# Cross-attention on Trainium2: plain fp32 projections, stacks cleared by VectorE, an early table, twelve warm-ups, and the second group's stacking held back

## The chip, the cores and the metric

The kernel runs on the eight cores of one Trainium2 chip, one batch element on each core, with no traffic between cores. The metric is the device time of the slowest core in microseconds (us), from the start of the program to its end. The traces cover the span from the first to the last instruction of each core, which is a little shorter than the device time.

## The reference

One cross-attention layer with a residual and a layer norm, all in fp32: eight batch elements, 512 query rows and 512 context rows of width 256, 16 heads of 16 dims.

```python
Q = (query @ Wq.T + bq)        # x:   8 x 512 x 256
K = (key_value @ Wk.T + bk)    # ctx: 8 x 512 x 256
V = (key_value @ Wv.T + bv)
scores = einsum('bhqd,bhkd->bhqk', Q, K) / sqrt(16)
context = einsum('bhqk,bhkd->bhqd', softmax(scores), V)
x = context @ W_o.T + b_o + query
return (x - mean(x)) / sqrt(var(x) + 1e-5) * ln_gamma + ln_beta
```

## The kernel before

Each core holds its batch element whole: x and ctx arrive transposed as two chunks (c = 0, 1) of 128 partitions by 512 columns each (`xT`, `cT`), the weights as 128 x 256 blocks (`qk_w`) and one 128 x 512 block (`v_w`). All loads are issued by SyncE's queue (SP) in the order of lines 251 to 260: W_Q0, X0, X1, W_K0, CTX0, CTX1, W_K1, W_Q1, W_V, v_bias. Two dependent stages follow.

**Start.** fp32 accuracy is had from reduced-precision (fp32r) matmuls: every operand is split into a rounded high part (`high`: ScalarE lines 490 to 493, VectorE lines 542 to 545) and the rest that was lost (`rest`, VectorE lines 547 to 550), and each product is three matmuls, high by high, rest by high, high by rest (`project` lines 297 to 309, `project_v` lines 311 to 323). The four projections Q0, K0, K1, Q1 (two blocks of heads of Q and of K) are done in that order, six fp32r matmuls of 512 columns each; V is projected in four row blocks (three before the first scores, one behind the second step), six fp32r matmuls of 256 columns each. `project` waits on PE for each operand it reads. Ahead of them PE runs `WARM_UP` = 7 matmuls on a zeroed tile `warm` (lines 422 to 428), which VectorE clears first (line 714).

The projections are split again, for the scores: ScalarE adds the bias and writes the rounded part (`high_part`, line 500; it waits for `qk_bias`, loaded by GpSimd's queue, line 785), VectorE writes the rest (`rest_part`, line 555). Three terms of each (rounded and rest) are then laid beneath each other by DMA from `q_parts` and `k_parts` into `q_stack` and `k_stack` (`stack_group`: SP lines 233 to 248, four DMAs for each group of heads; GpSimd lines 773 to 782, two DMAs). There are four groups of four heads; groups 0 and 1 need Q0 and K0 alone, groups 2 and 3 need K1 and Q1. The stacks have rows that no DMA writes, so they are cleared first: GpSimd clears the eight pieces (lines 787 to 790), two for each group, and the ones beside V (line 792), and `stacks_cleared` holds the DMAs back until then. On SP the order is: stacking of group 0, of group 1, load of `consts`, load of `o_w`, stacking of group 2, loads of `o_bias` and `residual`, stacking of group 3, loads of `gamma` and `beta`. On GpSimd: stacking of groups 0 to 3, then the sum of `residual` and `o_bias` (line 797).

**Main loop and end.** 32 steps s (`score`, line 353) each write two heads' scores for 128 keys to one of three PSUM buffers; ScalarE takes the exponential of each (line 524); PE multiplies it with V (`attend`, lines 371 and 384), two steps of scores to one `attend`. The score steps of group g begin at s = 8g, where PE waits for the group's six stacking DMAs (lines 331 to 337). Behind s = 8 PE sums a bound on the scores (`find_bound`, line 394), which needs `consts`. VectorE meanwhile adds V's bias, finds that bound, centres `o_w` and the residual and normalizes each finished group. At the end come the output projection (lines 404 to 411), the layer norm and three stores.

Of the kernel before, what the change touches and what calls it, by code (L numbers as in the profile page):

```python
# [31 lines left out]
GROUPS = HEADS // GROUP  # L32
SLOTS = GROUP // 2
# [5 lines left out]
TERMS = 3  # L39
# [4 lines left out]
K_BY_SP, K_BY_POOL = (0, 1), (2,)  # L44
# [19 lines left out]
Q0, K0, K1, Q1 = range(4)  # L64
BLOCK_OF = {Q0: 0, K0: 0, K1: 1, Q1: 1}

W_Q0, X0, X1, W_K0, CTX0, CTX1, W_K1, W_Q1, W_V = range(9)
WEIGHTS = {Q0: W_Q0, K0: W_K0, K1: W_K1, Q1: W_Q1}


AS_THEY_COME = [(c, w, d) for c in range(C) for w, d in ((0, 0), (1, 0), (0, 1))]
RESTS_LAST = sorted(AS_THEY_COME, key=lambda product: product[1])
PROJECTION = {Q0: AS_THEY_COME, K0: AS_THEY_COME, K1: RESTS_LAST, Q1: RESTS_LAST}
STORES = ((0, 2), (2, 3), (3, 4))
DIVIDED = GROUPS + 1

# [1 line left out]
def cross_attention(nc, x_t, ctx_t, x_rows, w_qk, w_v, w_o, qk_bias_in, v_bias_in, o_bias_in, gamma_in, beta_in,  # L78
                    consts_in, out):
    with ExitStack() as stack:  # L80
        def sb(name, shape, dt=F32):
            return stack.enter_context(nc.sbuf_tensor(name, shape, dt))
# [4 lines left out]
        def sem(name):  # L87
            return stack.enter_context(nc.semaphore(name))
# [10 lines left out]


        qk_w = sb("qk_w", [P, 4, C, P])
        qk_w_hi, qk_w_lo = sb("qk_w_hi", [P, 4, C, P], F32R), sb("qk_w_lo", [P, 4, C, P], F32R)
        v_w, v_w_hi, v_w_lo = sb("v_w", [P, C, D]), sb("v_w_hi", [P, C, D], F32R), sb("v_w_lo", [P, C, D], F32R)
        o_w, o_w_hi, o_w_lo = sb("o_w", [P, C, D]), sb("o_w_hi", [P, D], F32R), sb("o_w_lo", [P, D], F32R)
        cT, cT_hi, cT_lo = sb("cT", [P, C, S]), sb("cT_hi", [P, C, S], F32R), sb("cT_lo", [P, C, S], F32R)
        xT, xT_hi, xT_lo = sb("xT", [P, C, S]), sb("xT_hi", [P, C, S], F32R), sb("xT_lo", [P, C, S], F32R)


        k_parts = sb("k_parts", [P, BLOCKS, 2, S], F32R)
# [23 lines left out]
        var = sb("var", [P, T])  # L133
        squares = sb("squares", [P, T, D + 1])
        minus_half = sb("minus_half", [P, 1])
        rstd = sb("rstd", [P, T])
        gained = residual
        result = sb("result", [P, T, D])
# [13 lines left out]
        y_bank = [y[:, 0:D] for y in y_eps]  # L152

        operands = ("w_q0", "x0", "x1", "w_k0", "ctx0", "ctx1", "w_k1", "w_q1", "w_v")
        loaded, high_ready, rest_ready = [[sem(f"{n}_{what}") for n in operands] for what in ("loaded", "high", "rest")]
        o_w_loaded = sem("o_w_loaded")
        qk_bias_loaded, v_bias_loaded, o_bias_loaded = sem("qk_bias_loaded"), sem("v_bias_loaded"), sem("o_bias_loaded")
        gamma_loaded, beta_loaded = sem("gamma_loaded"), sem("beta_loaded")
# [25 lines left out]
            sem("row_copied"), sem("row_used"))  # L184

        out_rows = out.rearrange("(t p) d -> p t d", p=P)

        def split(n):

            if n in (X0, X1):  # L190
                return [t[:, n - X0] for t in (xT, xT_hi, xT_lo)]
            if n in (CTX0, CTX1):
                return [t[:, n - CTX0] for t in (cT, cT_hi, cT_lo)]
            if n == W_V:
                return [t[:].rearrange("p c d -> p (c d)") for t in (v_w, v_w_hi, v_w_lo)]
            which = {W_Q0: Q0, W_K0: K0, W_K1: K1, W_Q1: Q1}[n]
            return [t[:, which].rearrange("p c d -> p (c d)") for t in (qk_w, qk_w_hi, qk_w_lo)]

        def parts_of(n):

# [28 lines left out]
        def _(sp):  # L229
# [3 lines left out]
            def stack_group(g):  # L233

                b = g // BLOCKS
                sp.wait_ge(stacks_cleared, 2 * g + 2)
                if g % BLOCKS == 0:
                    sp.wait_ge(part_high, (Q0, Q1)[b] + 1)
                for t in Q_BY_SP:
                    if g % BLOCKS == 0 and Q_TERMS[t]:  # L240
                        sp.wait_ge(part_rest, (Q0, Q1)[b] + 1)
                    sp.dma_start(*term(g, t, True)).then_inc(q_stacked[g], 16)
                if g % BLOCKS == 0:
                    sp.wait_ge(part_high, (K0, K1)[b] + 1)
# [14 lines left out]
            load(v_w[:], w_v, loaded[W_V])  # L259
            load(v_bias[:], v_bias_in.partition_broadcast(P), v_bias_loaded)  # L260
            stack_group(0)
            stack_group(1)
            load(consts[:], consts_in, consts_loaded)
            load(o_w[:], w_o, o_w_loaded)
# [21 lines left out]

        @block.tensor
        def _(pe):
            def products(bank, left, right):

                for c in range(C):
                    (l_hi, l_lo), (r_hi, r_lo) = left(c), right(c)
                    yield bank, l_hi, r_hi, c == 0, False
                    yield bank, l_lo, r_hi, False, False
                    yield bank, l_hi, r_lo, False, c == C - 1

            def project(n):

                weights, data = WEIGHTS[n], X0 if n in (Q0, Q1) else CTX0
                weight_parts, data_parts = (qk_w_hi, qk_w_lo), (xT_hi, xT_lo) if n in (Q0, Q1) else (cT_hi, cT_lo)  # L300
                for i, (c, w, d) in enumerate(PROJECTION[n]):

                    if n in (Q0, K0) and w == 0:
                        pe.wait_ge((high_ready, rest_ready)[d][data + c], 1)
                    if d == 0 and c == 0:
                        pe.wait_ge((high_ready, rest_ready)[w][weights], 1)
                    last = nc.tensor.matmul(qk_bank[n], weight_parts[w][:, n, c], data_parts[d][:, c], start=i == 0,  # L307
                                            stop=i == C * TERMS - 1)
                last.then_inc(projected, 1)

            def project_v(t):

                bank = pv[:, t // 2, t % 2 * D:(t % 2 + 1) * D]
                rows = slice(t * P, (t + 1) * P)
                if t == 0:
                    pe.wait_ge(high_ready[W_V], 1)
                    pe.wait_ge(rest_ready[W_V], 1)
                for bank, lhs, rhs, start, stop in products(
                        bank, lambda c: (cT_hi[:, c, rows], cT_lo[:, c, rows]),
                        lambda c: (v_w_hi[:, c], v_w_lo[:, c])):  # L320
                    last = nc.tensor.matmul(bank, lhs, rhs, start=start, stop=stop)  # L321
                if t % 2:
                    last.then_inc(v_projected, 1)

# [128 lines left out]
            with pe.If(flag == 0):  # L453
                i = 0
# [32 lines left out]

        @block.scalar
        def _(act):
            def high(n):  # L490
                whole, hi, _ = split(n)
                act.wait_ge(loaded[n], 16)
                nc.scalar.copy(hi, whole).then_inc(high_ready[n], 1)  # L493

            def high_part(n):
                hi, _, bias = parts_of(n)
                if n == Q0:
# [8 lines left out]
                    nc.scalar.activation(squares[:, t], y_eps[t], ACT.Square, scale=D ** -0.5,  # L506
                                         accum_out=var[:, t:t + 1]).then_inc(var_ready, 1)

            for n in (X1, W_K0, CTX0, CTX1):
                high(n)  # L510
            high_part(Q0)
            high_part(K0)
            high(W_Q1)
            high(W_V)
            high_part(K1)

            high_part(Q1)
# [21 lines left out]

        @block.vector  # L540
        def _(dve):
            def high(n):
                whole, hi, _ = split(n)
                dve.wait_ge(loaded[n], 16)
                nc.vector.tensor_copy(hi, whole).then_inc(high_ready[n], 1)  # L545

            def rest(n):
                whole, hi, lo = split(n)
                dve.wait_ge(high_ready[n], 1)
                nc.vector.tensor_tensor(lo, whole, hi.bitcast(F32), ALU.subtract).then_inc(rest_ready[n], 1)  # L550

            def rest_part(n):
                hi, lo, bias = parts_of(n)
                dve.wait_ge(part_high, n + 1)
# [157 lines left out]
                    step(run, t)  # L712

            nc.vector.memset(warm[:], 0.0).then_inc(warm_ready, 1)  # L714
            for n in (W_Q0, X0):
                high(n)
                rest(n)
            for n in (X1, W_K0, CTX0, CTX1):
                rest(n)
            high(W_K1)  # L720
            rest_part(Q0)
            rest(W_K1)
            rest_part(K0)
            rest(W_Q1)
            rest(W_V)
            rest_part(K1)
            rest_part(Q1)
            add_v_bias(0)
# [36 lines left out]
        def _(pool):  # L765
# [17 lines left out]

            nc.gpsimd.memset(minus_half[:], -0.5).then_inc(power_ready, 1)
            pool.dma_start(qk_bias[:], qk_bias_in).then_inc(qk_bias_loaded, 16)

            for g in range(GROUPS):
                pairs = slice(g * SLOTS, (g + 1) * SLOTS)
                nc.gpsimd.memset(q_stack[:, pairs].bitcast(F32), 0.0).then_inc(stacks_cleared, 1)  # L789
                nc.gpsimd.memset(k_stack[:, pairs].bitcast(F32), 0.0).then_inc(stacks_cleared, 1)  # L790
                if g == 0:
                    nc.gpsimd.memset(v_ones[:, :, :, DK:2 * DK], 1.0).then_inc(ones_ready, 1)
            for g in range(GROUPS):
                stack_group(g)
            pool.wait_ge(residual_loaded, 16)
            pool.wait_ge(o_bias_loaded, 16)
            nc.gpsimd.tensor_tensor(residual[:], residual[:], o_bias[:].unsqueeze(1).to_broadcast([P, T, D]),  # L797
# [63 lines left out]
```

## Time and profile before

| what | value |
|---|---|
| median of 3 runs | 66.15 us (66.01 to 66.37) |
| the profiled execution's own time | 66.45 us |
| its span on the slowest core (core 0) | 64.7 us |
| spans of the eight cores | 63.5 to 64.7 us |
| TensorE matmul busy | 48.2 us, 74% of the span |
| VectorE busy | 40.5 us, 63% |
| ScalarE busy | 38.1 us, 59% |
| GpSimd busy | 17.9 us, 28% |

The profiled execution took 1.75 us more than the span of its slowest core (66.45 less 64.7), and 0.3 us more than the median of the three runs. Engine names in the rows: PE is the TensorE matmul, PEld its weight load, DVE VectorE, ACT ScalarE, POOL GpSimd, SP SyncE; a q behind a name is that engine's queue of instructions without compute. L545 is line 545 of the kernel.

### The profile page before, as it was taken

The numbers are of one execution on the slowest core, as the hardware profiler recorded it, in microseconds if no ns is written. First come the engines' busy times: TensorE is split into PE (matmuls) and PEld (weight loads), VectorE is DVE, ScalarE is ACT, GpSimd is POOL, SyncE is SP. The second block draws the span as 40 slices with busy tenths as digits, with TensorE's granted clock in tenths as the row PEclk, the third lists the DMA queues.
The fourth block names the chain that finished last, engine by engine and source line by source line (L and its number), as shares of the span: only waits on it lengthen the run. The fifth ranks groups of instructions, "written<-read, shape, count | busy, mean of one in ns | idle before, by whom it ended". The sixth has DMA issues, their size and how long they took to land.

```text
span 64.7 us, 1172 instructions; the slowest of 8 cores (63.5 to 64.7 us)
## 1 busy us (share of the span) xinstructions
PE 48.2 (74%) x327; PEld 24.9 (39%) x327; DVE 40.5 (63%) x82; ACT 38.1 (59%) x51; POOL 17.9 (28%) x28
## 2 busy tenths in 40 slices
PE   0891000799999777999999999999999989990000
PEld 0320000677878654233333232223455447960000
DVE  2079999994286806930688998888453265697000
ACT  0000198004394049999999999999999980532000
POOL 1999994001254840000004900000000000354000
PEclk9999999999999999999999999999999999999955
DMA  0296996000568899788798540000000000005410
GB/s 0 81 103 216 267 367 262 3 0 0 129 146 224 237 245 275 156 272 196 130 319 245 97 69 0 0 0 0 10 0 0 0 0 10 0 10 165 153 32 10
DMA packets 4572, 7.16 MB, mean 111 GB/s; under 512 B 720, under 2 KB 2256, under 8 KB 4560
## 3 DMA queue, kind: packets, MB, share of 16 engines
q1 hardware_dynamic: 4144, 5.97, 36.0%
q0 software_dynamic: 416, 1.05, 5.5%
q8 instruction: 5, 0.08, 0.6%
q14 instruction: 7, 0.06, 0.5%
HBM read 3.35 MB, written 0.52 MB: 60 GB/s over the span
## 4 chain that ended last, share of the span: by engine, by line
PE 35%; issue 16%; ACT 15%; DVE 14%; DMA 9%; ACTq 1%; POOL 1%; DVEq 0%; POOLq 0%; SPq 0%
ACT probs L524 14%; DVE qk_w_hi L545 11%; PE scores L353 9%; PE pv L371 9%; PE scores L307 8%; DMA k_stack<-k_parts 6%; DMA qk_w<-w_qk 4%; PE scores L411 2%; PE scores L404 2%; DVE k_parts L555 1%; ACT k_parts L500 1%; PE pv L384 1%; POOL rstd L770 1%; PE pv L404 1%; DVE result L706 1%
## 5 line engine op out<-in xcount | busy, mean ns | idle before, releaser
L524 ACT ACTIVATE probs<-scores 128x1024 f32<-128x1024 f32 x32 | 29.4, 1200 | 2.8 <-PE scores L353 2.8
L353 PE MATMUL scores<-q_stack,k_stack 64*128 64x512 f32 (+1 forms) x80 | 14.2, 418 | 1.1 <-DMA k_stack<-k_parts 0.7
L371 PE MATMUL pv<-probs,v_ones 128*32 128x512 f32 x96 | 12.8, 605 | 0.0
L353 PEld LDWEIGHTS scores<-q_stack,k_stack 64*128 64x128 f32 x80 | 7.2, 184 | 13.9 <-issue 13.4
L545 DVE CAST qk_w_hi<-qk_w 128x256 fp32r<-128x256 f32 x2 | 7.3, 3653 | 1.8 <-DMA qk_w<-w_qk 1.8
L770 POOL TENSOR_TENSOR rstd<-var,minus_half 128x1 f32<-128x1 f32 x4 | 2.2, 556 | 19.9 <-ACT squares L506 19.9
L307 PE MATMUL scores<-xT_hi,qk_w_hi 128*128 128x512 f32 x4 | 2.2, 546 | 6.7 <-DVE xT_hi L545 6.7
L493 ACT ACT_TABLE_LOAD x1 | 1.3, 1283 | 7.9 <-DMA xT<-x_t 7.9
L598 DVE STREAM_TRANSPOSE turned<-pv 128x512 f32<-128x512 f32 (+1 forms) x5 | 3.0, 606 | 4.4 <-PE pv L384 3.0
L797 POOL TENSOR_TENSOR residual<-residual,o_bias 128x1024 f32<-128x1024 f32 x1 | 2.4, 2374 | 11.4 <-DMA residual<-x_rows 11.4
L425 PE MATMUL pv<-warm 128*128 128x512 bf16 x7 | 3.1, 627 | 1.9 <-DVE warm L714 1.9
L384 PE MATMUL pv<-probs,v_ones 128*32 128x256 f32 x64 | 4.3, 384 | 0.2 <-ACT probs L524 0.2
L609 DVE TENSOR_TENSOR context<-turned,recip 128x256 f32<-128x256 f32 (+1 forms) x5 | 4.0, 799 | 0.5
L782 POOL DMA_DIRECT2D q_stack<-q_parts x4 | 2.1, 534 | 6.8 <-ACT q_parts L500 6.8
L307 PEld LDWEIGHTS scores<-xT_hi,qk_w_hi 128*128 128x128 f32 x4 | 1.0, 248 | 7.8 <-issue 7.7
L789 POOL MEMSET q_stack<- 128x1024 f32 x4 | 3.9, 970 | 0.0
L790 POOL MEMSET k_stack<- 128x1024 f32 x4 | 3.9, 970 | 0.0
L500 ACT ACTIVATE q_parts<-scores,qk_bias 128x512 fp32r<-128x512 f32 x2 | 1.4, 689 | 4.2 <-PE scores L307 4.2
L371 PEld LDWEIGHTS pv<-probs,v_ones 128*32 128x32 f32 x96 | 1.9, 108 | 2.7 <-issue 2.5
L563 DVE TENSOR_TENSOR v_ones<-pv,v_bias 128x512 f32<-128x512 f32 x2 | 1.4, 692 | 2.4 <-PE pv L321 2.3
L782 POOL DMA_DIRECT2D k_stack<-k_parts x4 | 2.1, 528 | 2.0 <-ACT k_parts L500 2.0
L500 ACT ACTIVATE k_parts<-scores,qk_bias 128x512 fp32r<-128x512 f32 x2 | 1.4, 689 | 1.9 <-PE scores L307 1.9
(91 smaller groups left out, 77.7 us busy)
## 6 DMA issues: line engine op xcount, KB each, us to landing
q_stack<-q_parts SPq DMA_DIRECT2D x8, 128.0 KB, 3.5
k_stack<-k_parts SPq DMA_DIRECT2D x8, 128.0 KB, 3.3
qk_w<-w_qk SPq DMA_DIRECT2D x4, 128.0 KB, 6.1
xT<-x_t SPq DMA_DIRECT2D x2, 256.0 KB, 5.7
cT<-ctx_t SPq DMA_DIRECT2D x2, 256.0 KB, 6.4
q_stack<-q_parts POOLq DMA_DIRECT2D x4, 128.0 KB, 3.6
k_stack<-k_parts POOLq DMA_DIRECT2D x4, 128.0 KB, 4.1
residual<-x_rows SPq DMA_DIRECT2D x1, 512.0 KB, 5.6
```

The lines of the kernel that those rows point to most:

```text
L307: last = nc.tensor.matmul(qk_bank[n], weight_parts[w][:, n, c], data_parts[d][:, c], start=i == 0, stop=i == C * TERMS - 1)
L353: last = nc.tensor.matmul(scores[:, s % RING, bank, col:col + q1 - q0], k_stack[rows_of(head), head // 2, kt * P:(kt + 1) * P], q_stack[ro ...
L371: last = nc.tensor.matmul(pv[LANES * j:LANES * (j + 1), g % 2, :], v_ones[:, kt, GROUP * g + j, :], probs[:, n % PROBS, j, :], start=kt == ...
L384: last = nc.tensor.matmul(context_bank(g, q0, q1)[LANES * j:LANES * (j + 1)], v_ones[:, kt, GROUP * g + j, :], probs[:, n % PROBS, 2 * par ...
L425: nc.tensor.matmul(pv[:, 0, :], warm[:, 0:P], warm[:], start=True, stop=True)
L500: nc.scalar.activation(hi, qk_bank[n], ACT.Identity, bias=bias).then_inc(part_high, 1)
L524: nc.scalar.activation(probs[:, n % PROBS, 2 * part:2 * part + 2, :], scores[:, s % RING], ACT.Exp, scale=SCORE_SCALE).then_inc(probs_read ...
L545: nc.vector.tensor_copy(hi, whole).then_inc(high_ready[n], 1)
L609: nc.vector.tensor_tensor(context[:, b0:b1, r:r + DK], turned[:, b0:b1, 0:DK], recip[:, b0:b1].unsqueeze(2).to_broadcast([P, b1 - b0, DK]) ...
L782: pool.dma_start(*term(g, t, of_q)).then_inc(done[g], 16)
L789: nc.gpsimd.memset(q_stack[:, pairs].bitcast(F32), 0.0).then_inc(stacks_cleared, 1)
L790: nc.gpsimd.memset(k_stack[:, pairs].bitcast(F32), 0.0).then_inc(stacks_cleared, 1)
```

## The change

The operands of the projections are no longer split: PE multiplies the loaded fp32 tiles directly, two matmuls for each Q or K projection and two for each row block of V, and waits for the loads themselves. All `high` and `rest` of inputs disappear from ScalarE and VectorE. The eight clears move from GpSimd to VectorE, behind the clear of `warm`; GpSimd keeps the ones beside V. ScalarE begins with a small exponential (`first_exp`), so its table is loaded then. `WARM_UP` goes from 7 to 12. Last, both SP and GpSimd wait between the stacking of group 0 and that of group 1, until all three K DMAs of group 0 have landed.

```diff
-WARM_UP = 7
+WARM_UP = 12
...
-AS_THEY_COME = [(c, w, d) for c in range(C) for w, d in ((0, 0), (1, 0), (0, 1))]
-RESTS_LAST = sorted(AS_THEY_COME, key=lambda product: product[1])
-PROJECTION = {Q0: AS_THEY_COME, K0: AS_THEY_COME, K1: RESTS_LAST, Q1: RESTS_LAST}
...
             stack_group(0)
+
+            sp.wait_ge(k_stacked[0], 16 * len(K_BY_SP))
+            sp.wait_ge(k_stacked_pool[0], 16 * len(K_BY_POOL))
             stack_group(1)
...
             def project(n):
-
-                weights, data = WEIGHTS[n], X0 if n in (Q0, Q1) else CTX0
...
+                data, landed = (xT, X0) if n in (Q0, Q1) else (cT, CTX0)
+                pe.wait_ge(loaded[WEIGHTS[n]], 16)
                 for c in range(C):
+                    if n in (Q0, K0):
+                        pe.wait_ge(loaded[landed + c], 16)
+                    last = nc.tensor.matmul(qk_bank[n], qk_w[:, n, c], data[:, c], start=c == 0, stop=c == C - 1)
                 last.then_inc(projected, 1)
...
                 if t == 0:
-                    pe.wait_ge(high_ready[W_V], 1)
-                    pe.wait_ge(rest_ready[W_V], 1)
...
+                    pe.wait_ge(loaded[W_V], 16)
+                for c in range(C):
+                    last = nc.tensor.matmul(bank, cT[:, c, t * P:(t + 1) * P], v_w[:, c], start=c == 0, stop=c == C - 1)
...
-            for n in (X1, W_K0, CTX0, CTX1):
-                high(n)
+
+            act.wait_ge(power_ready, 1)
+            nc.scalar.activation(first_exp[:], minus_half[:], ACT.Exp)
             high_part(Q0)
             high_part(K0)
-            high(W_Q1)
-            high(W_V)
             high_part(K1)
...
             nc.vector.memset(warm[:], 0.0).then_inc(warm_ready, 1)
-            for n in (W_Q0, X0):
-                high(n)
-                rest(n)
-            for n in (X1, W_K0, CTX0, CTX1):
-                rest(n)
-            high(W_K1)
+
+            for g in range(GROUPS):
+                pairs = slice(g * SLOTS, (g + 1) * SLOTS)
+                for stacks in (q_stack, k_stack):
+                    nc.vector.memset(stacks[:, pairs].bitcast(F32), 0.0).then_inc(stacks_cleared, 1)
             rest_part(Q0)
-            rest(W_K1)
             rest_part(K0)
-            rest(W_Q1)
-            rest(W_V)
             rest_part(K1)
...
-            for g in range(GROUPS):
-                pairs = slice(g * SLOTS, (g + 1) * SLOTS)
-                nc.gpsimd.memset(q_stack[:, pairs].bitcast(F32), 0.0).then_inc(stacks_cleared, 1)
-                nc.gpsimd.memset(k_stack[:, pairs].bitcast(F32), 0.0).then_inc(stacks_cleared, 1)
-                if g == 0:
-                    nc.gpsimd.memset(v_ones[:, :, :, DK:2 * DK], 1.0).then_inc(ones_ready, 1)
+            nc.gpsimd.memset(v_ones[:, :, :, DK:2 * DK], 1.0).then_inc(ones_ready, 1)
             for g in range(GROUPS):
                 stack_group(g)
+                if g == 0:
+                    pool.wait_ge(k_stacked[0], 16 * len(K_BY_SP))
+                    pool.wait_ge(k_stacked_pool[0], 16 * len(K_BY_POOL))
```

## Rows read from the trace of the kernel before

**Rows 1.** The page: its first line, and the granted clock in 40 slices.

```profile
span 64.7 us, 1172 instructions; the slowest of 8 cores (63.5 to 64.7 us)
...
PEclk9999999999999999999999999999999999999955
```

**Rows 2.** The chain that ended last, core 0: start us, us, what.

```profile
3.56 7.03 DVE qk_w_hi L545
...
11.70 5.47 PE scores L307 x12
...
17.26 0.70 ACT k_parts L500
...
18.05 0.76 DVE k_parts L555
...
18.88 3.68 DMA k_stack<-k_parts
...
23.01 0.51 PE scores L353 x2
...
54.61 0.43 PE pv L411 x2
55.05 0.36 PE scores L404 x3
```

**Rows 3.** Timeline of core 0 up to 12 us: start us, us, engine, line, operation, [idle before].

```profile
1.24 0.48 DVE L714 MEMSET warm<- 128x512 bf16 x1 [1.24 <-PEq L811]
...
1.62 0.71 POOL L785 DMA_DIRECT2D qk_bias<-qk_bias_in  x1 [0.46 <-issue]
...
1.87 3.15 PE L425 MATMUL pv<-warm 128*128 128x512 bf16 x7 [1.87 <-DVE warm L714]
...
7.89 1.28 ACT L493 ACT_TABLE_LOAD   x1 [7.89 <-DMA xT<-x_t]
...
9.46 0.97 POOL L790 MEMSET k_stack<- 128x1024 f32 x1
```

**Rows 4.** Core 6, tile cT: the issue of ctx's loads (ns), and their landing.

```profile
L231 SPq DMA_DIRECT2D cT<-ctx_t x2: 432/432/432, 2.9 to 3.4; - x2
...
DMA to landing us min/median/max: 7.8/7.9/8.0
```

**Rows 5.** Core 0, tile cT: the landing of ctx's loads.

```profile
DMA to landing us min/median/max: 6.3/6.4/6.5
```

**Rows 6.** Core 0, tile k_stack, 18.5 to 19.2 us: landing of three DMAs.

```profile
DMA to landing us min/median/max: 2.3/3.1/3.7
```

**Rows 7.** Timeline of core 0, PE alone: the first short matmul of the projections.

```profile
17.31 0.39 PE L307 MATMUL scores<-cT_lo,qk_w_hi 128*128 128x512 f32 x1
```

**Rows 8.** Timeline of core 0, SP's queue: group 1's stacking, then consts.

```profile
19.49 1.40 SPq L242 DMA_DIRECT2D q_stack<-q_parts  x2
20.95 2.49 SPq L248 DMA_DIRECT2D k_stack<-k_parts  x2
23.48 0.61 SPq L231 DMA_DIRECT2D consts<-consts_in  x1
```

**Rows 9.** Timeline of core 0 in the main loop.

```profile
28.95 0.91 PE L353 MATMUL scores<-q_stack,k_stack 64*128 64x512 f32 x4
...
30.67 0.25 PE L394 MATMUL pv<-consts,peak_product 128*1 128x8 f32 x4
...
34.84 2.37 POOL L797 TENSOR_TENSOR residual<-residual,o_bias 128x1024 f32<-128x1024 f32 x1 [11.42 <-DMA residual<-x_rows]
...
47.56 0.72 DVE L598 STREAM_TRANSPOSE turned<-pv 128x512 f32<-128x512 f32 x1 [1.38 <-PE pv L371]
...
51.47 1.50 PE L384 MATMUL pv<-probs,v_ones 128*32 128x256 f32 x24
```

**Rows 10.** Core 0, tile k_stack, 21 to 22 us: landing of three DMAs.

```profile
DMA to landing us min/median/max: 4.0/4.0/5.6
```

**Rows 11.** DMA issues by line: KB each, us from issue to landing.

```profile
consts<-consts_in SPq DMA_DIRECT2D x1, 68.0 KB, 4.1
```

More of the change, by code:

```diff
@@ L101, in cross_attention @@
         qk_w = sb("qk_w", [P, 4, C, P])
-        qk_w_hi, qk_w_lo = sb("qk_w_hi", [P, 4, C, P], F32R), sb("qk_w_lo", [P, 4, C, P], F32R)
-        v_w, v_w_hi, v_w_lo = sb("v_w", [P, C, D]), sb("v_w_hi", [P, C, D], F32R), sb("v_w_lo", [P, C, D], F32R)
+        v_w = sb("v_w", [P, C, D])
         o_w, o_w_hi, o_w_lo = sb("o_w", [P, C, D]), sb("o_w_hi", [P, D], F32R), sb("o_w_lo", [P, D], F32R)
-        cT, cT_hi, cT_lo = sb("cT", [P, C, S]), sb("cT_hi", [P, C, S], F32R), sb("cT_lo", [P, C, S], F32R)
-        xT, xT_hi, xT_lo = sb("xT", [P, C, S]), sb("xT_hi", [P, C, S], F32R), sb("xT_lo", [P, C, S], F32R)
+        cT, xT = sb("cT", [P, C, S]), sb("xT", [P, C, S])
         k_parts = sb("k_parts", [P, BLOCKS, 2, S], F32R)
@@ L135, in cross_attention @@
         minus_half = sb("minus_half", [P, 1])
+        first_exp = sb("first_exp", [P, 1])
         rstd = sb("rstd", [P, T])
@@ L154, in cross_attention @@
         operands = ("w_q0", "x0", "x1", "w_k0", "ctx0", "ctx1", "w_k1", "w_q1", "w_v")
-        loaded, high_ready, rest_ready = [[sem(f"{n}_{what}") for n in operands] for what in ("loaded", "high", "rest")]
+        loaded = [sem(f"{n}_loaded") for n in operands]
         o_w_loaded = sem("o_w_loaded")
@@ L186, in cross_attention @@
         out_rows = out.rearrange("(t p) d -> p t d", p=P)
[L188 to L197, printed above, removed]
         def parts_of(n):
@@ L288, in _, with project @@
         def _(pe):
-            def products(bank, left, right):
+            def project(n):
+                data, landed = (xT, X0) if n in (Q0, Q1) else (cT, CTX0)
+                pe.wait_ge(loaded[WEIGHTS[n]], 16)
                 for c in range(C):
[L292 to L297, printed above, removed]
-                weights, data = WEIGHTS[n], X0 if n in (Q0, Q1) else CTX0
[L300 to L308, printed above, removed]
+                    if n in (Q0, K0):
+                        pe.wait_ge(loaded[landed + c], 16)
+                    last = nc.tensor.matmul(qk_bank[n], qk_w[:, n, c], data[:, c], start=c == 0, stop=c == C - 1)
                 last.then_inc(projected, 1)
@@ L313, in project_v @@
                 bank = pv[:, t // 2, t % 2 * D:(t % 2 + 1) * D]
-                rows = slice(t * P, (t + 1) * P)
                 if t == 0:
-                    pe.wait_ge(high_ready[W_V], 1)
-                    pe.wait_ge(rest_ready[W_V], 1)
[L318 to L321, printed above, removed]
+                    pe.wait_ge(loaded[W_V], 16)
+                for c in range(C):
+                    last = nc.tensor.matmul(bank, cT[:, c, t * P:(t + 1) * P], v_w[:, c], start=c == 0, stop=c == C - 1)
                 if t % 2:
@@ L489, in _ @@
         def _(act):
[L490 to L493, printed above, removed]
             def high_part(n):
@@ L541, in _ @@
         def _(dve):
[L542 to L550, printed above, removed]
             def rest_part(n):
```

## The prediction

> **What bounds the kernel now.** I read the page first, then the chain of waits, then the timeline of the start. The profiled execution took 66.45 us on a span of 64.7, so 1.75 lie outside the span; it is 0.3 above the median of the runs shown [rows 1]. The sum below is made against this execution, and the 0.3 comes off at the end.
>
> In the chain [rows 2] the reader is to see that the first third of the span is a start, in which the main loop cannot begin until 23.01. Its largest piece is one VectorE cast of 128x256, 7.03 us from 3.56 to 10.59. The timeline [rows 3] shows what it sat through: GpSimd's clears, the last of which ends at 10.43. The cast ends 0.16 later. Only then does PE get its first operands, at 11.70. From there the chain is twelve matmuls for Q0 and K0 (5.47), ScalarE's part of K (0.70), VectorE's rest (0.76), the DMA of that rest into the stack (3.68), then the first scores. After 23.01 PE and ScalarE run densely to the end, and the change touches no compute there. So the question is when the loop can begin, and whether the held stacking stalls it.
>
> **The change, part by part.** I reckon from the loop's start to the end of the span as before, 64.7 - 23.01 = 41.7 us, and look for the new start.
>
> *No splits.* The cast, the waits for split inputs and everything behind them go. What is late next is the loads themselves. ScalarE's first wait shows X1 landed by 7.89 on core 0 [rows 3]; ctx is issued behind it. On core 6 ctx0 lands at 2.9 + 7.8 = 10.7 and ctx1 at 3.4 + 8.0 = 11.4 [rows 4]; on core 0 at 2.9 + 6.3 = 9.2 and 3.4 + 6.5 = 9.9 [rows 5]. The kernel before hid this spread of 1.5 us under the cast; now it shows, and the slowest core counts. I take core 6's landing for the slowest, core 0's for the low end.
>
> *Plain fp32 matmuls.* The output projection already has both kinds on 256 columns: two records of a plain fp32 product take 0.43, three fp32r ones 0.36 [rows 2]. So a Q or K projection, two plain products of 512 columns, is 4 x 0.43 = 1.71 (before 6 x 0.24 = 1.43), and a V row block 0.86 (before 0.71). This part by itself costs: 0.28 for each projection and 0.15 for each block, all on PE, about 1.6 for the whole start. Q0 ends at 7.89 + 0.86 = 8.75 on core 0, ahead of ctx0, so it is hidden by the loads; X is issued ahead of ctx on every core. K0 is then 10.7 + 1.71 = 12.4 on core 6.
>
> *From K0 to the loop.* Two paths run beside each other. PE: K1, Q1 and three V blocks, 2 x 1.71 + 3 x 0.86 = 6.0, so PE is free at 18.4. Stack: 12.4, 0.70 for ScalarE and 0.76 for VectorE with 0.05 between steps gives 13.95; SP issues, and 3.7 later (group 0's K took 2.3 to 3.7 [rows 6]) it has landed at 17.65; in the chain PE starts 0.46 after landing (18.88 + 3.68 = 22.56, then 23.01), so 18.1. PE is later by 0.3. The loop starts at **18.4** on core 6; by the same steps at 9.2 + 1.7 + 6.0 = 16.9 on core 0.
>
> *Clears on VectorE.* They follow the clear of `warm`, which ends at 1.72. None of this form is in the trace. Nearest rows: VectorE's 128x512 bf16 in 0.48, GpSimd's 128x1024 fp32 in 0.97 [rows 3]. By elements the first gives 2 x 0.48 = 0.97 too; by bytes 4 x 0.48 = 1.94. I take 0.97, which two rows give: eight end at 1.72 + 7.8 = 9.5, while VectorE's first other work, Q0's rest, comes at about 8.75 + 0.7 = 9.45. Cost nothing; K0's rest is the cover. At 1.94 they end at 17.2 (a rival below). The Trainium skill (VectorE: DVE Perf Modes, Zero memsets can be issued as uint32) says that a memset takes one cycle per element whatever its type; by that rule the by-bytes end falls away. Whether a clear sits through GpSimd's remaining one, as the cast did, costs 0 to 0.97, still ahead of K0's rest.
>
> *Early table.* The 1.28 at 7.89 [rows 3] moves to ScalarE's idle start. Before, one load served copy, identity and exponential, so I take no second one. Gain nothing by itself: its old place is gone too. The bias that ScalarE's first part needs is still asked for at 1.62 [rows 3], 7 us ahead.
>
> *Twelve warm-ups.* Seven took 3.15 from 1.87, 0.45 each, so twelve end at about 7.1 where the clock stays low: no later than X1. Before, the projections began at 1.2 GHz (5.47 for twelve of 512 columns) after PE had been idle since 5.02, and their first short matmul came at 17.31 [rows 7], 5.6 us into an unbroken run. Now the run begins at 1.87, so full clock is due by about 7.5, ahead of K0 at 9.2 to 10.7. If it came 1 us into K0 I would lose 0.5.
>
> *The hold.* SP waits at 17.65 for group 0; queued behind it are group 1, `consts`, `o_w`, group 2, `o_bias`, `residual`, group 3, gamma and beta; on GpSimd groups 1 to 3 and the residual's sum. Before, SP began group 1 at 19.49 [rows 8], 3.5 ahead of the loop; now 0.75 ahead. So everything on SP is up to 2.75 later against the loop.
> - Group 1 is wanted at s = 8, the second half of the stretch from 28.95 [rows 9], 6.35 into the loop: 24.75. Four issues at 0.70 put the last at 17.65 + 2.1 = 19.75. Landing takes 3.7 [rows 6] to 5.6 with group 2 and 3 in flight beside it [rows 10]: 23.45 to 25.35. I take 3.7, as less is in flight now: 1.3 to spare, at worst 0.6 late.
> - `consts` is issued 4.0 behind group 1's first DMA [rows 8], at 21.65, and lands 4.1 later [rows 11], 25.75; PE wants it at 30.67 - 23.01 = 7.66 into the loop [rows 9], 26.05. Hidden by 0.3; at 5.6 it is 1.2 late.
> - The residual's sum (34.84) and with it VectorE's centring slip by 2.75; 1.38 of that goes into VectorE's idle time before the turn at 47.56, and the turn, 1.4 later, still ends at 49.7, ahead of the last half's products at 51.47 [rows 9]. Nothing.
> What the hold may give back is a shorter landing for group 0 (2.3 instead of 3.7). PE would not feel it, as PE is the later path.
>
> **Sum.** Start 18.4 + 41.7 = 60.1 of span, + 1.75 = 61.85, - 0.3 = 61.55 against the median of 66.15: about 61.6. With core 0's loads on all cores: 16.9 + 41.7 + 1.75 - 0.3 = 60.05.
>
> **Rivals.**
> - *The hold takes the place of the wait removed.* Group 1 or `consts` come late at s = 8, by 0.6 to 1.2 as worked out. For: 0.3 us of cover for `consts`. Against: both are bounded by landings taken under heavier traffic. It gives 62.2 to 62.8. Chance 0.15.
> - *VectorE becomes the bound.* Clears by bytes end at 17.2; two rests of 0.76 follow, 18.75, plus 3.7 and 0.46: start 22.9, so 66.0 and no change. Against: two rows say 0.97. Chance 0.03.
> - *Slower: the clock stays low through the projections.* Place: K0 to the third V block, 7.7 us of PE work at 2.4 GHz. From 10.7 at 1.2 GHz it ends at 10.7 + 15.4 = 26.1: 26.1 + 41.7 + 1.75 - 0.3 = 69.25. With a rise at time r the end is r + 7.7 - (r - 10.7)/2, which passes 23.0 at r = 19.9; it decides only from there. For: loads now set gaps between Q0 and K0, up to about 2 us. Against: the unbroken warm-ups are nearly as long as the run that raised the clock before. Chance 0.03.
> - *Slower: a denser PE is throttled for all cores.* The granted clock reads 9 in every slice of the loop [rows 1], on this core. If it fell while PE is dense, the 31.6 us from 23.01 to 54.61 [rows 2] and the 7.7 before would stretch, since PE and ScalarE take nearly the same time there. The Trainium skill (TensorE: Matmul & The Clock Gate, Part 1) states 13/16 of the clock once three cores of a die run dense matmuls; as an estimate from that page, 39.3 x 3/13 = 9.1 more, 70.7. The rows of this case do not bear it out: the loop was as dense before. Chance 0.02.
> - *The change doesn't do what it says:* a second table load of 1.28 before ScalarE's first part. It falls before K0 and is hidden: the forecast's time. No chance of its own.
>
> **How the numbers follow.** The forecast (loads, then PE) has 0.77 and spreads from 60.0 (core 0's loads) to 62.5 (ctx 0.9 later than on core 6); the hold reaches 62.8. I give 60.0 to 63.2, which takes in both and 0.4 for a clock that rises late in K0. It leaves out the low clock, the throttle and the slow clears. Less than 0.5% (0.33 us) is about what a measurement of this kernel cannot tell from no change. Faster 0.92, same 0.03, slower 0.05.
>
> **What would show it.** In the changed profile: no cast ahead of PE; PE's projections begin as X lands and K0 as ctx lands (9 to 11.5); projection records of about 0.43 apart at 2.4 GHz; VectorE's clears of 0.97 each, done by 10; the first scores between 16.5 and 18.5, released by PE itself and not by a DMA; no wait at s = 8 or ahead of the sum of the bound; a loop and tail of 41.7. The forecast is wrong if the first scores wait for a stack, if the projections' matmuls are 0.85 apart, or if PE stands idle at s = 8.

## The result and the profile after

The changed kernel took 61.67 us (median of four runs, 61.41 to 62.76) beside 66.26 for the kernel before (66.01 to 66.66): a ratio of 0.9289 [0.922, 0.9358]. Executions that ran longer while cores of a die (0 to 3, or 4 to 7) showed a lower granted clock, mostly 0.81 to 0.86, are left out, and such cores of a profile too, which leaves some experiments too few for a ratio (of those, and of the late table, whose ratio of 0.9648 [0.9596, 0.9701] counts two such, single times and the profile are used). The profiled execution took 61.57 us; its slowest core is core 2.

The page's first line and the granted clock (before: [rows 1]):

```profile
span 59.7 us, 1111 instructions; the slowest of 8 cores (57.6 to 59.7 us)
...
PEclk9999999999999999999999999999999999999995
```

The chain that ended last, core 2 (before: [rows 2]), start us, us, what:

```profile
2.93 7.35 DMA cT<-ctx_t
10.41 5.39 PE scores L284 x12
15.80 2.59 PE pv L293 x12
18.39 0.46 PE scores L325 x2
...
24.34 0.43 PE scores L325 x2
24.78 0.45 issue
25.23 0.51 PE scores L325 x2
```

Three things are to be seen. The cast of 7.03, the two splitting steps and the DMA of 3.68 are gone from the chain; what is left ahead of the loop is one load, the projections, and PE itself. The first scores come at 18.39 instead of 23.01. And there is a new piece, 0.45 at 24.78, in which PE waits ahead of step s = 8; no such piece stood there before.

The timeline of core 2 (before: [rows 3, 8]): start us, us, engine, line, operation, [idle before].

```profile
1.24 1.28 ACT L478 ACT_TABLE_LOAD   x1 [1.24 <-POOL minus_half L736]
...
1.87 5.28 PE L397 MATMUL pv<-warm 128*128 128x512 bf16 x12 [1.87 <-DVE warm L670]
1.89 0.91 DVE L675 MEMSET q_stack<- 128x1024 f32 x1 [0.16 <-issue]
...
2.32 0.97 POOL L738 MEMSET v_ones<- 128x1024 f32 x1
...
9.41 0.91 DVE L675 MEMSET k_stack<- 128x1024 f32 x1 [0.16 <-issue]
...
10.41 3.67 PE L284 MATMUL scores<-cT,qk_w 128*128 128x512 f32 x8 [0.38 <-DMA cT<-ctx_t]
...
17.16 1.17 SPq L227 DMA_DIRECT2D q_stack<-q_parts  x2
17.66 0.53 POOL L734 DMA_DIRECT2D q_stack<-q_parts  x1 [3.42 <-DMA k_stack<-k_parts]
...
18.38 2.02 SPq L233 DMA_DIRECT2D k_stack<-k_parts  x2
...
20.25 0.53 POOL L734 DMA_DIRECT2D k_stack<-k_parts  x1
20.44 0.84 SPq L216 DMA_DIRECT2D consts<-consts_in  x1
```

The table load and the warm-ups lie where the kernel has nothing else to do; the eight clears run from 1.89 to 10.32. The last five rows are the hold: both queues stand still until 17.16 and 17.66, and then issue everything at once. SP sends group 1's four DMAs and `consts`; GpSimd sends six more, those of groups 1, 2 and 3 back to back, since Q1 and K1 are done by then (the rest of Q1, the last to come, ends at 17.44).

The landing of group 0's K DMAs on core 2, then of the K DMAs issued about the time of group 1's last one, which is among them (18.9 to 20 us on core 2, 17.6 to 18.3 on core 6; before: [rows 6, 10]):

```profile
DMA to landing us min/median/max: 2.3/2.9/3.1
```
```profile
DMA to landing us min/median/max: 4.2/4.6/5.5
```
```profile
DMA to landing us min/median/max: 3.6/4.0/5.9
```

Core 6's wait, in PE's timeline:

```profile
24.49 0.49 PE L325 MATMUL scores<-q_stack,k_stack 64*128 64x512 f32 x2 [1.35 <-DMA k_stack<-k_parts]
```

Seven of the eight cores wait at s = 8, for 0.45 to 1.35; core 5 does not. On the seven, group 1's last DMA took 5.5 to 6.0 to land, on core 5 4.8, and PE began the scores 0.59 behind each of the seven landings. Core 2 has the longest span since ctx reached it last, and of the seven it waits least.

**Where the time went**, slowest core against slowest core. I call "loop" the time from the first scores to the start of VectorE's last turn (the last STREAM_TRANSPOSE of 128x256 from `pv` into `turned`), and "tail" what follows. Before: 23.01 + 30.95 + 10.74 = 64.7. After: 18.32 + 31.10 + 10.28 = 59.7. So 4.69 comes from the start, 0.15 is lost in the loop, 0.46 is gained in the tail and 0.12 lost outside the span: 4.88, the 66.45 less 61.57 of the two profiled executions. The loop is 30.95 on core 5, which does not wait, and 31.1 to 32.0 on the others: the wait less about 0.3. The tail varies from core to core, from 9.7 to 10.9 before, 9.5 to 10.4 after, and 9.8 to 11.1 in a second profile of the changed kernel, so its 0.46 cannot be put down to the change.

### The profile page after: what moved, and what is told of

The parts are those of the page before. It is cut to its first block, busy times and chain, and to the rows that moved or that the text cites. A ratio compares the mean times of both kernels' runs of the same rounds, so it can differ in the third digit from the quotient of the medians.

```text
span 59.7 us, 1111 instructions; the slowest of 8 cores (57.6 to 59.7 us)
## 1 busy us (share of the span) xinstructions
PE 49.7 (83%) x316; PEld 22.1 (37%) x316; DVE 33.8 (57%) x78; ACT 35.7 (60%) x46; POOL 10.8 (18%) x20
## 4 chain that ended last, share of the span: by engine, by line
PE 53%; DMA 12%; issue 11%; ACT 9%; SPq 3%; POOL 1%; ACTq 1%; DVE 1%; POOLq 0%; DVEq 0%
PE pv L343 17%; PE scores L325 15%; DMA cT<-ctx_t 12%; PE scores L284 9%; ACT probs L490 9%; PE pv L293 4%; SPq L216 3%; PE scores L383 2%; PE scores L376 2%; PE pv L356 1%; POOL rstd L722 1%; PE pv L376 1%; DVE result L662 1%; PE pv L383 1%; ACTq L495 1%
## 5 line engine op out<-in xcount | busy, mean ns | idle before, releaser
L397 PE MATMUL pv<-warm 128*128 128x512 bf16 x12 | 5.3, 627 | 1.9 <-DVE warm L670 1.9
L284 PE MATMUL scores<-xT,qk_w 128*128 128x512 f32 x8 | 4.2, 630 | 0.7 <-DMA xT<-x_t 0.7
L619 DVE BATCH_NORM_STATS2 residual_stats<-residual 128x6 f32<-128x256 f32 x4 | 1.5, 418 | 5.5 <-POOL residual L746 5.4
L675 DVE MEMSET k_stack<- 128x1024 f32 x4 | 3.6, 912 | 0.7 <-issue 0.7
L675 DVE MEMSET q_stack<- 128x1024 f32 x4 | 3.6, 912 | 0.6 <-issue 0.6
L284 PE MATMUL scores<-cT,qk_w 128*128 128x512 f32 x8 | 3.7, 601 | 0.4 <-DMA cT<-ctx_t 0.4
L293 PE MATMUL pv<-v_w,cT 128*128 128x256 f32 x16 | 3.9, 386 | 0.0
L293 PEld LDWEIGHTS pv<-v_w,cT 128*128 128x128 f32 x16 | 3.0, 190 | 1.2 <-issue 0.8
L397 PEld LDWEIGHTS pv<-warm 128*128 128x128 bf16 x12 | 1.6, 140 | 4.6 <-issue 4.6
L511 DVE SCALAR_TENSOR_TENSOR k_parts<-scores,qk_bias,k_parts 128x512 fp32r<-128x512 f32 x2 | 1.5, 751 | 2.5 <-ACT k_parts L467 2.5
```

The costliest lines, as they stand in the source:

```text
L284: last = nc.tensor.matmul(qk_bank[n], qk_w[:, n, c], data[:, c], start=c == 0, stop=c == C - 1)
L293: last = nc.tensor.matmul(bank, cT[:, c, t * P:(t + 1) * P], v_w[:, c], start=c == 0, stop=c == C - 1)
L397: nc.tensor.matmul(pv[:, 0, :], warm[:, 0:P], warm[:], start=True, stop=True)
L675: nc.vector.memset(stacks[:, pairs].bitcast(F32), 0.0).then_inc(stacks_cleared, 1)
```

## The experiments

All ratios are to the kernel before on the same chip; the runs used several chips, on which the kernel before took 66.26 to 66.53. "Wait" is PE's idle time ahead of s = 8.

### The hold

**The changed kernel again**, no edit.

> The changed kernel once more, beside its variants on one chip. Every theory: 61.3 to 62.2 us, ratio to before about 0.93; first scores at 16.5 to 18.5 us by core, and an idle stretch of 0.4 to 1.4 us ahead of the first scores of group 1 on most cores.

Three executions count, 62.02, 62.27 and 62.33; the ratio is 0.9377 [0.9333, 0.942]. All eight cores wait, 0.72 to 1.33, and all loops are longer than 30.95 (31.36 to 31.97). The single short wait of the slowest core in the first profile was luck. The three executions that counted there (61.41, 61.57, 61.77) were all below these three; why is not shown, as only one of each was profiled.

**Without the hold**

```diff
-            sp.wait_ge(k_stacked[0], 16 * len(K_BY_SP))
-            sp.wait_ge(k_stacked_pool[0], 16 * len(K_BY_POOL))
...
-                if g == 0:
-                    pool.wait_ge(k_stacked[0], 16 * len(K_BY_SP))
-                    pool.wait_ge(k_stacked_pool[0], 16 * len(K_BY_POOL))
```

> The changed kernel without the two waits between group 0 and group 1. Theory A (PE, not the stack, sets the loop's start, so the hold only delays group 1): first scores stay where they are by core and by loads, the idle stretch at group 1 goes, the loop is shorter by 0.2 to 1.0 us, time 0.3 to 0.9 us below the changed kernel run beside it. Theory B (the hold keeps group 0's landing short and so carries part of the gain): group 0's last K DMA lands in 3.7 us or more instead of 3.1 to 3.5, PE waits for it ahead of the first scores, time 0.3 us or more above the changed kernel.

The theory that the hold costs time stands: 61.26 to 61.82 us in five executions, ratio 0.9265 [0.9227, 0.9303], on the same chip as the run above and outside its interval; 0.0112 of 66.39 is 0.74 us. No core waits, and the loop is 30.94 to 30.96 on all eight. PE on core 5, from K0 to s = 8:

```profile
10.08 3.67 PE L281 MATMUL scores<-cT,qk_w 128*128 128x512 f32 x8
...
18.11 0.73 PE L322 MATMUL scores<-q_stack,k_stack 64*128 64x512 f32 x4
...
24.05 0.91 PE L322 MATMUL scores<-q_stack,k_stack 64*128 64x512 f32 x4
```

The busy time of each engine in stretches of 2 us, for this core and then for core 2 of the changed kernel, shows what the DMA engines did meanwhile (the last two columns are their mean busy share, and GB/s):

```profile
16.00:18.00 2.00, 2.00 (x10) 1.48 (x8) 1.31 (x2) 0.25 (x1) 1.20 (x3) 1.00 0.91 258
18.00:20.00 2.00, 1.94 (x11) 1.17 (x12) 0.13 (x1) 1.29 (x2) 0.88 (x2) 1.00 0.90 247
20.00:22.00 2.00, 1.78 (x14) 0.51 (x14) 1.99 (x4) 2.00 (x3) 0.00 (x0) 1.00 0.92 280
```
```profile
16.00:18.00 2.00, 2.00 (x11) 1.76 (x10) 0.98 (x2) 0.59 (x1) 0.34 (x1) 1.00 0.18 42
18.00:20.00 2.00, 2.00 (x10) 0.98 (x8) 0.47 (x1) 1.07 (x2) 2.00 (x5) 1.00 0.82 172
20.00:22.00 2.00, 1.77 (x15) 0.67 (x14) 1.77 (x3) 2.00 (x3) 0.78 (x2) 1.00 1.01 258
```

Without the hold the DMA engines are 0.90 to 0.92 busy throughout. With it they stand nearly idle (0.18) from 16 to 18, as group 0's last DMA lands (16.99) and the next ones are only being issued, and are then full (1.01) while group 1 lands. Group 1's last DMA is also issued earlier without the hold, 0.6 to 1.7 ahead of the first scores instead of 0.7 to 1.3 behind them, and lands in 3.9 to 5.0 on the eight cores. On average the hold issues it 2.0 later against the first scores, and its landing takes 1.4 longer. What the hold was worth can be read too: group 0's K took 2.6 to 3.9 to land on core 5 without it, 2.3 to 3.1 on core 2 with it. On three cores (0, 4, 7) PE then waits 0.16 to 0.36 ahead of the first scores. That is less than what the hold costs at s = 8.

**The hold alone**, put into the kernel before: the same waits added, nothing else.

> The kernel before with the hold alone. Here the first scores do wait for the stack. Theory A: group 0 lands up to 0.6 us earlier, but group 1 begins up to 2.5 us later against the loop, so PE idles 0.8 us or more ahead of group 1's first scores; net 0 to 0.8 us slower than before (66.2 to 67.0). Theory B: a shorter landing wins, 0.4 us or more faster than before.

It cost more than either theory gave: 68.05 us, 1.0253 [1.0211, 1.0295]. The chain of core 4, its slowest:

```profile
18.73 2.89 DMA k_stack<-k_parts
...
23.71 5.82 DMA k_stack<-k_parts
29.52 0.56 issue
30.08 0.59 PE scores L356 x2
```

The first scores come at 21.74 to 22.27 (before: 22.25 to 23.01), but the second K DMA, group 1's, takes 5.82, and PE waits 1.43 to 1.68. On the three cores that wait 1.57 or more (1, 4, 5) a second cost follows. Stretches of 1 us on core 5, which waits 1.68 until 30.14; the column ahead of the last two is the granted clock:

```profile
29.00:30.00 1.00, 0.00 (x0) 0.00 (x0) 0.00 (x0) 1.00 (x2) 0.00 (x0) 1.00 0.95 183
30.00:31.00 1.00, 0.85 (x6) 0.45 (x10) 0.00 (x0) 0.06 (x1) 0.00 (x0) 0.63 0.54 189
31.00:32.00 1.00, 1.00 (x8) 0.13 (x1) 0.00 (x0) 0.98 (x1) 0.00 (x0) 0.50 0.75 172
32.00:33.00 1.00, 1.00 (x10) 0.45 (x7) 0.06 (x1) 0.05 (x1) 0.00 (x0) 0.50 0.98 207
33.00:34.00 1.00, 1.00 (x8) 0.39 (x12) 0.89 (x4) 0.37 (x1) 0.00 (x0) 0.67 0.75 134
34.00:35.00 1.00, 1.00 (x10) 0.19 (x4) 0.79 (x5) 1.00 (x2) 0.00 (x0) 1.00 0.65 79
```

The clock falls to half for some 3.4 us. Loops are 33.6 to 33.8 on these three cores and 32.1 to 32.3 on the other five, whose clock stays at 1.00.

**The late table**, the changed kernel without its early exponential:

```diff
-            act.wait_ge(power_ready, 1)
-            nc.scalar.activation(first_exp[:], minus_half[:], ACT.Exp)
```

> The changed kernel (with the hold) without the early exponential, so that ScalarE loads its table ahead of Q0's first part. Theory A (hidden: the load falls between Q0 and K0): the load of 1.28 us sits after Q0's projection, first scores still about 7.9 us behind the first matmul of K0, time as the changed kernel, 61.5 to 62.5. Theory B (it is on the stack's path): Q0's part and with it SP's four DMAs of group 0 slip by about 1 us, first scores 8.5 us or more behind K0's first matmul, 62.5 and up.

I had held this edit to be worth nothing, and that fell, though by few times: two executions count, 63.15 and 63.76, which is 0.8 to 1.7 us more than the three of the changed kernel above, on another chip. The load now sits ahead of Q0's part; ScalarE on core 6:

```profile
10.02 1.28 ACT L467 ACT_TABLE_LOAD   x1 [10.02 <-PE scores L284]
```

The first scores come 7.9 to 8.9 behind K0 (7.8 to 8.4 in the changed kernel's two profiles), on three cores with a wait for the stack. The hold's end slips further than they do. On core 0 SP goes on 7.07 behind K0's first matmul in the changed kernel (16.60 less 9.53) and 8.27 here (17.14 less 8.87), 1.20 later, while the first scores slip by 0.68 (7.88 to 8.56). Waits at s = 8 are 0.44 to 1.66, and on cores 0, 2 and 6 (1.66, 1.57, 1.57) the clock falls as above. Core 0, its wait and the clock behind it:

```profile
25.54 0.53 PE L325 MATMUL scores<-q_stack,k_stack 64*128 64x512 f32 x2 [1.66 <-ACT probs L488]
```
```profile
25.50:26.00 0.50, 0.46 (x4) 0.23 (x4) 0.00 (x0) 0.00 (x0) 0.00 (x0) 0.88 0.97 340
26.00:26.50 0.50, 0.50 (x6) 0.19 (x8) 0.00 (x0) 0.29 (x1) 0.00 (x0) 0.50 0.86 258
```

Their loops are 33.5 to 33.6. Whether the table would cost anything without the hold was not tried by itself; in "plain fp32 alone" below, which has a late table and no hold, seven cores wait for the stack.

### The start

**Casts on ScalarE**, in the kernel before: all high parts of the inputs on ScalarE, all rests on VectorE; splits, GpSimd's clears and seven warm-ups stay.

```diff
-            for n in (X1, W_K0, CTX0, CTX1):
+            for n in (W_Q0, X0, X1, W_K0, CTX0, CTX1, W_K1):
                 high(n)
...
-            for n in (W_Q0, X0):
-                high(n)
-                rest(n)
-            for n in (X1, W_K0, CTX0, CTX1):
+            for n in (W_Q0, X0, X1, W_K0, CTX0, CTX1):
                 rest(n)
-            high(W_K1)
```

> The kernel before with all casts of the inputs on ScalarE (those of W_Q0, X0 and W_K1 move from VectorE); splits, GpSimd's clears, seven warm-ups and the late table stay, no hold. Theory A (most of the gain is the one cast that sat behind GpSimd's clears): no instruction of the start takes over 1.5 us, PE's projections begin at 8 us or earlier instead of 11.70, first scores at 18.8 to 20.5 us, time 62.3 to 64.2 us. Theory B (the plain fp32 products are what the gain comes from): first scores at 21.5 us or later, time 65 us or more.

Ratio 0.9451 [0.9352, 0.955]: 3.65 us (3.0 to 4.3), out of the 4.7 of the whole change (0.0711 of 66.26). No cast is long any more, though GpSimd clears as before. The timeline of core 7, its slowest:

```profile
5.15 1.28 ACT L493 ACT_TABLE_LOAD   x1 [5.15 <-DMA qk_w<-w_qk]
...
7.62 0.77 PE L307 MATMUL scores<-xT_hi,qk_w_hi 128*128 128x512 f32 x1 [2.60 <-ACT xT_hi L493]
```

PE's projections begin at 7.62 instead of 11.70 [rows 2], and the first scores come at 17.16 to 19.5 on the eight cores. So it was the cast that sat behind GpSimd's clears that held the kernel, and not the splitting as such. The other half of this test, the casts left on VectorE and the clears taken off GpSimd, was not run.

**Plain fp32 alone**: the changed kernel without the hold, with GpSimd's clears, the late table and seven warm-ups.

> The kernel before with plain fp32 projections alone: GpSimd's clears, seven warm-ups, the late table, no hold. Theory A (loads, then PE, set the start; the other parts add little): Q0 as X lands, but Q0 and part of K0 at 1.2 GHz, so K0 ends 0.5 to 2 us later than in the changed kernel; first scores at 18.5 to 20 us on the slowest core, time 61.8 to 63.5 us. Theory B (the clears on GpSimd hold VectorE or the DMAs back as before): first scores at 21 us or later, 65 us or more.

Two executions count, 63.59 and 63.95 (the kernel before on this chip: 66.53); no ratio. The first scores are at 17.84 to 21.27. Core 2 has them last:

```profile
1.87 3.15 PE L394 MATMUL pv<-warm 128*128 128x512 bf16 x7 [1.87 <-DVE warm L665]
5.69 1.10 PE L281 MATMUL scores<-xT,qk_w 128*128 128x512 f32 x2 [0.67 <-DMA xT<-x_t]
9.51 2.04 PE L281 MATMUL scores<-xT,qk_w 128*128 128x512 f32 x2 [2.72 <-DMA xT<-x_t]
11.34 5.69 PE L281 MATMUL scores<-cT,qk_w 128*128 128x512 f32 x8
11.63 1.28 ACT L464 ACT_TABLE_LOAD   x1 [11.63 <-PE scores L281]
```

Eight matmuls take 5.69 where the changed kernel takes 3.67, as they begin at the low clock after PE's idle times (the granted clock reads 0.50 from 8.7 to 15.5); and the table load stands between Q0 and its part. On the other seven cores PE waits 0.6 to 1.7 for the stack ahead of the first scores. The next run has GpSimd's clears and no such wait, so the late table is the likely cause; which of the parts left out it was is not shown.

**GpSimd clears again**, in the changed kernel.

```diff
-            for g in range(GROUPS):
-                pairs = slice(g * SLOTS, (g + 1) * SLOTS)
-                for stacks in (q_stack, k_stack):
-                    nc.vector.memset(stacks[:, pairs].bitcast(F32), 0.0).then_inc(stacks_cleared, 1)
```

with the old loop back on GpSimd.

> The changed kernel with the eight clears back on GpSimd, ahead of its DMAs, and nothing of VectorE in their place. Theory A (a clear on GpSimd only hurts a VectorE cast beside it, and there is none any more): same as the changed kernel within 0.3 us, 61.4 to 62.0. Theory B (clears on GpSimd hold back the stacking DMAs of group 0 or VectorE's rests): 0.5 us or more slower, 62.2 and up.

One time counts, 61.75. On cores 2 to 5 the first scores come 7.83 to 7.91 behind K0, as in the changed kernel. With no cast left on VectorE it makes no difference that these runs show who clears; one time is too little to exclude a small one.

**Seven warm-ups**, in the changed kernel (`WARM_UP` from 12 to 7).

> The changed kernel with seven warm-ups instead of twelve. Theory A (the five more keep PE busy until X lands, so that K0 runs at 2.4 GHz): PE idles from 5.0 us until X lands, K0 and part of K1 run at 1.2 GHz (0.85 us between records of 512 columns) on most cores, first scores 0.8 to 2.5 us later, time 62.3 to 64 us. Theory B (they are hidden): same as the changed kernel within 0.3 us.

Two times count, 62.44 and 63.24. From the landing of ctx0 to the first scores it takes 8.0 to 8.4 on all eight cores of the changed kernel's first profile. Here it is the same on cores 0, 2, 4 and 6, but 9.4 to 9.7 on cores 1, 3, 5 and 7, where the first matmuls of K0 begin 0.85 apart (the low clock) instead of 0.43. Core 7, behind a long idle time:

```profile
8.65 1.72 PE L284 MATMUL scores<-xT,qk_w 128*128 128x512 f32 x2 [2.35 <-DMA xT<-x_t]
10.16 4.71 PE L284 MATMUL scores<-cT,qk_w 128*128 128x512 f32 x8
```

There K0 and K1 take 4.71 instead of 3.67. Five more warm-ups are worth some 1.4 to 1.6 us on such a core, and nothing on the others. Twelve do not always do: in the profile without the hold, core 6 waits 1.90 for X behind its twelve, the granted clock reads 0.50 from 8.8 to 12.2, and the first scores come 9.75 behind ctx0; it is the slowest core there.

### Looking for more

**Two row blocks of V ahead of the loop, no hold** (`V_FIRST` from 3 to 2).

> The changed kernel without the hold, and with two of the four V blocks ahead of the first scores instead of three. Theory A (PE is the later of the two paths by little): the first scores come 0.3 to 0.7 us earlier than with three blocks and now wait for the stack's DMA; time 0.1 to 0.5 us below the run without the hold. Theory B (the stack is already the later path, or the block moved behind the first scores stalls ScalarE by as much): no difference within 0.2 us.

Slower than three by 0.7 us: 0.9369 [0.9318, 0.942]. The first scores gain little, since they now wait for the stack; and two blocks inside the loop make ScalarE idle. Core 4:

```profile
17.94 0.73 PE L322 MATMUL scores<-q_stack,k_stack 64*128 64x512 f32 x4 [0.82 <-DMA k_stack<-k_parts]
...
21.13 7.44 ACT L487 ACTIVATE probs<-scores 128x1024 f32<-128x1024 f32 x8 [0.66 <-PE scores L322]
```

The loop is 31.7.

**Four row blocks, no hold** (`V_FIRST` = 4).

> The changed kernel without the hold, with all four V blocks ahead of the first scores and the old order of projections. Theory A (PE is the later path, so each block there moves the start by its own 0.86): first scores 8.7 us behind K0's first matmul, the loop shorter by 0.4 to 0.8, time within 0.4 us of the neighbour. Theory B (the stack is the later path): first scores stay at 7.9 to 8.2 behind K0, time 0.4 us or more below the neighbour.

No execution counts for the time, which stays open. On six cores the first scores come 8.76 to 8.77 behind K0, one block of 0.86 later, and the loop stays at 30.95 to 30.97 on seven cores (31.87 on the eighth, where the granted clock falls to 0.50 from 22.3 to 25.7). One block inside the loop is free, then, and three ahead of it are the best of the three counts by the profiles.

**Q1 ahead of K0, no hold, four row blocks**: PE does Q0, Q1, K0, K1, and W_Q1 is loaded ahead of W_K0.

```diff
-W_Q0, X0, X1, W_K0, CTX0, CTX1, W_K1, W_Q1, W_V = range(9)
+W_Q0, X0, X1, W_Q1, W_K0, CTX0, CTX1, W_K1, W_V = range(9)
```

> A candidate: no hold, Q1's weights loaded ahead of K0's, projections in the order Q0, Q1, K0, K1, and all four V blocks ahead of the first scores. Theory A (PE's idle time while ctx lands is free, and PE work behind K0 is what it pays for): first scores wait for the stack, about 7.7 us behind K0's first matmul; the loop is shorter by 0.4 to 0.8 us; time 0.2 to 0.8 us below the neighbour without the hold. Theory B (ctx lands later by what is loaded ahead of it, and stack, not PE, binds): 0 to 0.5 us above the neighbour.

One time, 62.89. Q1 fits into the wait for ctx, but ctx lands later, K0 begins at 10.14 to 10.8 on the four cores that count (8.2 to 10.5 in the next run, same chip), and PE waits 0.5 to 0.7 for the stack, so no gain shows; one time decides little.

**No hold, once more**, no edit to it.

> The changed kernel without the hold once more, as the neighbour of the next three. Every theory: 61.2 to 61.9 us, ratio to before 0.92 to 0.93, loop (first scores to VectorE's last turn) 30.95 us on every core.

One execution counts, 62.0, too few for a second ratio. The profile repeats the mechanism: loops of 30.94 to 30.96 on all cores, first scores at 16.84 to 18.37. The version without the hold remains the best one found; its ratio rests on one chip.

## Why the prediction was right, and where it was wrong

The forecast was 61.6 and the median is 61.67, but two of its steps missed, and the number holds partly because a term that nobody had moved made up for one of them.

**The loads next.** Right. K0 was to begin at 10.7 on a slowest core; it began at 10.41, when ctx0 had landed (2.93 + 7.35).

**Plain fp32.** Right. Three projections took 5.39 (forecast 3 x 1.71 = 5.13) and three blocks 2.59 (2.58). From K0 to the first scores it is 7.98 by the chain (forecast 7.7), and PE itself, not a stack, sets the end, as forecast; the loop starts at 18.39 against 18.4.

**The clears.** Right, at 0.91 each and 1.07 from one to the next, the row's 0.91 being shorter than the stride by an issue of 0.16; I had 0.97, so they end at 10.32 instead of 9.5, still ahead of VectorE's next work at 10.94. The by-bytes end of 1.94 is excluded. The Trainium skill's rule (VectorE: DVE Perf Modes, Zero memsets can be issued as uint32) agrees with the trace: 1024 elements in 1.07, and 512 of bf16 in 0.48.

**Twelve warm-ups.** Right in this profile: 5.28, ending at 7.15 on core 2, and the matmuls of K0 begin 0.42 to 0.51 apart (2.4 GHz) on all eight cores. On cores 1, 3, 5 and 7 the last warm-ups already ran at 2.4 GHz, so they end at 5.9 to 6.3. Seven left the first matmuls of K0 at the low clock on four cores of eight, and twelve did on one of eight without the hold.

**The hold, the main miss.** The prediction kept "1.3 to spare" at s = 8 and gave the wait a chance of 0.15; PE idle at s = 8 was one of its own signs of being wrong. Its two other figures were good: the last DMA of group 1 was issued at 19.1 on core 2 (forecast 19.75), and PE asked for it at 24.78 (forecast 24.75). The landing was wrong: I took 3.7, "as less is in flight now", and it was 5.5 to 6.0 on the seven cores that waited. This very DMA's 5.6 stood in [rows 10], and I put it aside as an upper bound. Its reason had it backwards. A hold does not thin out the traffic, it bunches it: ten stacking DMAs are released within 3.6 us behind an idle stretch (without the hold they are issued over 5.0, from 13.89 to 18.89 on core 5), GpSimd's groups 2 and 3 among them, which were not due for a long time. A second term was put at nothing: between a landing and PE's scores the sum counted 0.46 for group 0 and none for group 1, where 0.59 passed. On core 2 the DMA landed at 24.64, ahead of PE's 24.78, and the whole wait of 0.45 lies in this term. By 5.6 the prediction's own sum gave the 62.2 to 62.8 of the rival, and the repeated runs at 62.02 to 62.33 lie at its lower end. The first profile's slowest core waited 0.45 alone, and its tail was 0.46 shorter than that of the kernel before, so the sum came out: in this part the number was luck.

**The early table, "gain nothing by itself".** Wrong beside the hold. I priced the 1.28 by the path to the first scores and not by the path to the hold's end, which it delays too; by the two times that count the late table cost 0.8 to 1.7 us; on its three slowest cores the loops are 33.5 to 33.6 (31.4 to 32.0 in the changed kernel again), so most of it lies in the wait and the clock behind it.

**`consts` and the residual.** Hidden, as forecast: on the four cores looked at (0, 2, 4, 6) PE's timeline shows no wait ahead of the sum of the bound or of the last half's products, but for 0.22 behind ScalarE.

**The rivals.** VectorE did not become the bound. The throttle of a dense PE did not show in the profiled execution: the granted clock reads 1.00 through the loop on all eight cores, so the Trainium skill's 13/16 (TensorE: Matmul & The Clock Gate, Part 1) is not borne out there. The level does exist in these traces: in the profile of "GpSimd clears again" cores 0, 1, 6 and 7, two of each die, read 0.81 (13/16) from 12 to 13 us on, and their loops are 32.65 with no wait at s = 8. What brings it on is not shown. The table is loaded once.

**What the gain was.** The part of the prediction that counted most, that the cast behind GpSimd's clears held the start, was shown by moving VectorE's three casts and nothing else: 3.65 of 4.7 us. The Trainium skill (SBUF — State Buffer, Who interferes with whom) says that a VectorE cast can need the port pair that it shares with GpSimd and is then blocked outright, while an operation with at most one SBUF input outside those modes is not. The trace agrees on both: the cast sat until the clears were through (7.03, [rows 2, 3]), and VectorE's two clears that ran beside GpSimd's 2.32 to 3.29 took 0.91 like the six others. The Trainium skill has the lock held for one instruction; here the cast was held through eight of GpSimd in a row.

## What to carry to other kernels

Price a wait that is added to a queue by everything that it releases at once, on every queue that it holds, and take the landing time of the very DMA that is wanted next, under the traffic that the release makes. Where a start is long, look for a single operation whose row is many times its kind's usual one, and try moving that before rewriting what is around it. An edit that is hidden on one path may lie open on another that a companion edit has just created, so each edit is to be priced with the others in place.

## What the runs showed of the hardware

A wait of PE in the midst of dense work could cost a second time. Idle times of 1.57 to 1.68 ahead of s = 8 were followed by some 3.4 us at a granted clock of 0.50 (1.2 GHz), in two kernels and on all six cores that had them, and their loops were 33.5 to 33.8, while the seven cores that waited 1.43 to 1.52 kept 1.00 and had 32.1 to 32.3. The length of one wait does not settle it: waits of 1.80 to 2.08 among the projections (core 5 of the changed kernel again, cores 0 and 7 of no hold once more) were not followed by a fall, and with four row blocks core 7 fell behind 0.81 and 0.42. What else decides, these runs do not show.

Group 0's K stacking DMAs landed in 2.3 to 3.6 on the eight cores of the changed kernel, with no later group beside them. Group 1's last one took 4.8 to 6.0 when ten were released together, with the DMA engines at a busy share of 1.01 (core 2), and 3.9 to 5.0 without the hold.
